# Half of the edge-attribute walk moved into the message pass of a four-layer graph network

## The diff under test

In the message pass VectorE does two tiles of the walk at the end of each group, the first 208 of 416, from its own three load buffers; states are held in `aggT[:, 2]`, and loads and stores, four tiles at a time, go on SyncE's queue between the window loads. The walk's own stage does the other 208 tiles in 52 slots, followed by 10 slots without steps; update parts are 8 slots apart and not 18, and the search is placed anew. TensorE's work of the update is ordered by the same slots, and not part by part. The constants of the walk are made ahead of the pass, and some SBUF tiles live longer.

```diff
-STEPS = LANE // STEP_TILES
+UPD_PERIOD = 8
+EARLY = 2 * NG
+STEPS = (LANE - EARLY) // STEP_TILES
+SLOTS_LEFT = (LANE - EARLY) // TG
+ALL_SLOTS = max(SLOTS_LEFT, (NB // 5 - 1) * UPD_PERIOD + 30)
+SEARCH = (3, 6, 24, 44)
+EARLY_BUFS, EARLY_HELD = 3, 4
+LOAD_LAG, STORE_LAG = 3, 6
-UPD_PERIOD = 18
...
+    def early_maxima(self, t):
+        at = (t // TG % EARLY_HELD * TG + t % TG) * 2 * AF
+        return self.aggT[:, 2, at:at + AF]
...
                     sp_bases = []
-                    pipelined(sp, [(fetch_index, 3), (fetch_window, 0)])
+
+                    def load_early(q):
+                        if q >= EARLY_BUFS:
+                            sp.wait_ge(self.attr_summed, (q - EARLY_BUFS + 1) * TG)
+                        attributes = self.a["edge_attr_96"]
+                        sp.dma_start(early_rows[:, q % EARLY_BUFS, :], bass.AP(
+                            attributes.tensor, attributes.offset + q * TG * AF, [[LANE * AF, P], [1, TG * AF]])
+                        ).then_inc(early_in[q % EARLY_BUFS], 16)
+
+                    def store_early(q):
+                        sp.wait_ge(self.attr_summed, (q + 1) * TG)
+                        at = q % EARLY_HELD * TG * 2 * AF
+                        sp.dma_start(by_lane[:, q * TG:(q + 1) * TG, :], self.aggT[:, 2, at:at + TG * 2 * AF].rearrange(
+                            "p (t d) -> p t d", t=TG)).then_inc(early_out[q % EARLY_HELD], 16)
+
+                    def early(i, s):
+
+                        g = i * SLOTS + s
+                        for q in range(g * EARLY // NG // TG, (g + 1) * EARLY // NG // TG if g + 1 < NG else early_batches + 1):
+                            if EARLY_BUFS <= q - LOAD_LAG < early_batches:
+                                load_early(q - LOAD_LAG)
+                            if 0 <= q - STORE_LAG:
+                                store_early(q - STORE_LAG)
+                    for q in range(EARLY_BUFS):
+                        load_early(q)
+                    pipelined(sp, [(fetch_index, 3), (fetch_window, 0), (early, 0)])
...
+                    def early_step(t):
+                        q = t // TG
+                        if t % TG == 0:
+                            dve.wait_ge(early_in[q % EARLY_BUFS], 16 * (q // EARLY_BUFS + 1))
+                            if q >= EARLY_HELD:
+                                dve.wait_ge(early_out[q % EARLY_HELD], 16 * (q // EARLY_HELD))
+                        row = early_rows[:, q % EARLY_BUFS, t % TG * AF:(t % TG + 1) * AF]
+                        if t > 0:
+                            dve.wait_ge(self.attr_maxed, t)
+                        nc.vector.scalar_tensor_tensor(
+                            out=self.early_maxima(t), in0=self.early_maxima(t - 1) if t > 0 else self.attr_lowest[:],
+                            scalar=self.lane_line[:, t:t + 1], in1=row, op0=ALU.min, op1=ALU.max
+                        ).then_inc(self.attr_maxed, 1)
+                        if t > 0:
+                            dve.wait_ge(self.attr_summed, t)
+                        nc.vector.scalar_tensor_tensor(
+                            out=self.early_sums(t), in0=self.early_sums(t - 1) if t > 0 else self.attr_none[:, 0:AF],
+                            scalar=self.attr_carry[:, t:t + 1], in1=row, op0=ALU.mult, op1=ALU.add
+                        ).then_inc(self.attr_summed, 1)
+
+                    def early_steps(i, s):
+                        g = i * SLOTS + s
+                        for t in range(g * EARLY // NG, (g + 1) * EARLY // NG):
+                            early_step(t)
...
                         pipelined(dve, [(acc[0], 0), (by_nodes, 5), (acc[1], 0), (hot[0], 4), (hot[1], 4), (acc[2], 0),
-                                        (add, 3), (acc[3], 0)])
+                                        (add, 3), (acc[3], 0), (early_steps, 0)])
...
             def chunk_work(s, work_at):
                 for c in range(len(parts)):
-                    if 0 <= s - UPD_PERIOD * c + 2 < 2 * UPD_PERIOD:
-                        work_at(c, s - UPD_PERIOD * c)
+                    work_at(c, s - UPD_PERIOD * c)
...
-                    for c in range(len(parts) + 1):
-                        if c < len(parts):
-                            for b in parts[c]:
-                                multiply(b)
-                            for b in parts[c][0:2]:
-                                base(b)
-                        if c == 0:
+
+                    def update_work(c, d):
+                        b0 = parts[c].start
+                        if -3 <= d < PART - 3:
+                            multiply(b0 + d + 3)
+                        if 10 <= d < 10 + PART:
+                            base(b0 + d - 10)
+                        if 24 <= d < 24 + PART:
+                            turn(b0 + d - 24)
+                    for s in range(-3, ALL_SLOTS):
+                        if s == SEARCH[0] + 2:
                             spread_heads()
...
-                        if s == 50:
+                        if s == SEARCH[2]:
                             dve.wait_ge(level_in[0], 16 * NB)
                             not_over(SLICES, levels[:], slice(0, NB), within)
...
-                        if s == 88:
+                        if s == SEARCH[3]:
                             dve.wait_ge(level_in[1], 16 * NB)
                             not_over(SLICES, levels[:], slice(0, NB), within)
...
-                    for s in range(LANE // TG):
-                        for t in range(s * TG, (s + 1) * TG):
+                    for s in range(ALL_SLOTS):
+                        for t in range(EARLY + s * TG, min(EARLY + (s + 1) * TG, LANE)):
                             step(t)
                         chunk_work(s, update_work)
                         search(s)
```

More of the change, by code:

```diff
@@ L650, in load, with lane_attributes, early_sums @@
             engine.dma_start(tile, source, allow_slow_non_contiguous=True).then_inc(sem, 16)
+    def lane_attributes(self, layer):
+        self.attr_states = self.nc.dram_tensor("attr_states", [P * LANE + P, 2 * AF], F32).ap()
+        self.attr_carry = self.sb("attr_carry", [P, LANE], ctx=layer)
+        self.attr_none = self.sb("attr_none", [P, 2 * AF], ctx=layer)
+        self.attr_lowest = self.sb("attr_lowest", [P, AF], ctx=layer)
+        self.attr_cleared, self.attr_maxed, self.attr_summed = (self.sem(f"attr_{k}") for k in (
+            "cleared", "maxed", "summed"))
+    def early_maxima(self, t):
+        at = (t // TG % EARLY_HELD * TG + t % TG) * 2 * AF
+        return self.aggT[:, 2, at:at + AF]
+    def early_sums(self, t):
+        at = (t // TG % EARLY_HELD * TG + t % TG) * 2 * AF
+        return self.aggT[:, 2, at + AF:at + 2 * AF]
     def sum_pass(self, name, table, width, window_table, window_width, attention, ahead=None):
@@ L666, in sum_pass @@
         tile_added = self.events(*(f"tile_added{t}" for t in range(TG)))
+        early_in = [self.sem(f"early_in{k}") for k in range(EARLY_BUFS)]
+        early_out = [self.sem(f"early_out{k}") for k in range(EARLY_HELD)]
+        early_batches = EARLY // TG
+        by_lane = self.attr_states[0:P * LANE, :].rearrange("(p t) d -> p t d", t=LANE)
         with ExitStack() as ctx:
+            early_rows = self.sb("early_rows", [P, EARLY_BUFS, TG * AF], ctx=ctx)
             index = self.sb(f"{name}_index", [P, SLOTS, TG], I32, ctx)
@@ L699, in _ @@
                     sp_bases = []
-                    pipelined(sp, [(fetch_index, 3), (fetch_window, 0)])
+                    def load_early(q):
[20 more added lines that the diff above has]
+                    pipelined(sp, [(fetch_index, 3), (fetch_window, 0), (early, 0)])
+                    for q in range(early_batches + 1 - LOAD_LAG, early_batches):
+                        load_early(q)
+                    for q in range(early_batches + 1 - STORE_LAG, early_batches):
+                        store_early(q)
+                    for k in range(EARLY_HELD):
+                        sp.wait_ge(early_out[k], 16 * len(range(k, early_batches, EARLY_HELD)))
                 @block.gpsimd
@@ L775, in of_tile @@
                         return lambda i, s: stage(i, s, t)
+                    def early_step(t):
[21 more added lines that the diff above has]
+                            early_step(t)
+                    nc.vector.memset(self.attr_lowest[:], -FLT).then_inc(self.attr_cleared, 1)
+                    nc.vector.memset(self.attr_none[:], 0.0).then_inc(self.attr_cleared, 1)
+                    nc.vector.tensor_scalar(self.attr_carry[:], self.lane_line[:], 0.0, None, ALU.is_gt
+                                            ).then_inc(self.attr_cleared, 1)
+                    dve.wait_ge(self.attr_cleared, 3)
                     acc = [of_tile(accumulate, t) for t in range(TG)]
@@ L880, in update_and_attributes @@
             "multiplied", "based", "relued", "stats", "aggregated", "root", "inverted", "centred", "added"))
```

(97 more changed lines are left out.)

## The program it belongs to

```python
# layer 0: messages and their sums per destination, then the node update
msg_in = jnp.concatenate([x[row], x[col]], axis=-1)
messages = jax.nn.relu(msg_in @ W_msg + b_msg)
aggregated = jax.ops.segment_sum(messages, col, num_segments=x.shape[0])
h = jax.nn.relu(jnp.concatenate([x, aggregated], axis=-1) @ W_upd + b_upd)
# ... then a layer norm with gamma and beta, added to x
# layer 1: sum, largest and mean of 96 attributes over the edges of each node, then an MLP
out1 = jax.ops.segment_sum(edge_attr, col, num_segments=n)
cnt = jax.ops.segment_sum(jnp.ones((edge_attr.shape[0], 1), edge_attr.dtype), col, num_segments=n)
out2 = jax.ops.segment_max(edge_attr, col, num_segments=n)
out3 = out1 / jnp.maximum(cnt, 1.0)
h = jnp.concatenate([x, out1, out2, out3, u[batch]], axis=1)
h = jax.nn.relu(h @ W1 + b1) @ W2 + b2
```

## Baseline

| | us |
|---|---|
| median of 3 runs | 2814.63 (2811.62 to 2823.35) |
| the profiled execution | 2818.79 |
| its span | 2817.2 |
| VectorE busy | 1426.5 (51%) |
| GpSimd busy | 1467.7 (52%) |
| TensorE matmuls busy | 1159.6 (41%) |
| first and last gather of the message pass start at | 96.3, 726.4 |
| first and last walk instruction on line 1179 start at | 755.9, 1000.4 |

### Profiler output for the unedited kernel

The page is one execution under the profiler, slowest core; times in us unless marked ns, Lnnn a source line. Parts: engine busy times, 40 slices in busy tenths (PEclk is TensorE's granted clock), DMA queues, the critical chain, the costliest instruction groups (busy, mean ns, idle before and its releaser), DMA issues. The chain is left out here.

```text
span 2817.2 us, 19840 instructions
## 1 busy us (share of the span) xinstructions
PE 1159.6 (41%) x4862; PEld 835.6 (30%) x4862; DVE 1426.5 (51%) x3661; ACT 452.4 (16%) x920; POOL 1467.7 (52%) x1472
## 2 busy tenths in 40 slices
PE   6457776676856539999800000000015111111104
PEld 4356666566633325565500000000003000000003
DVE  4255565565799933222154684756653333333341
ACT  3011111111101101111200000000022332222231
POOL 3556666666253330100175767667243777777733
PEclk9688888988856559999955555555556555555557
DMA  4566666666677730000054665656314655555543
GB/s 127 168 180 199 193 200 190 197 194 191 176 268 261 250 107 16 14 10 8 20 174 146 204 217 167 213 159 210 135 52 134 209 194 191 182 180 180 184 158 98
DMA packets 210401, 447.75 MB, mean 159 GB/s; under 512 B 46661, under 2 KB 119226, under 8 KB 210287
## 3 DMA queue, kind: packets, MB, share of 16 engines
q1 hardware_dynamic: 140345, 260.41, 26.5%
q0 software_dynamic: 69136, 185.22, 24.2%
q10 hardware_dynamic: 806, 0.87, 0.1%
HBM read 276.43 MB, written 169.68 MB: 158 GB/s over the span
## 5 line engine op out<-in xcount | busy, mean ns | idle before, releaser
L711 POOL DMA_INDIRECT msg_rows<-message_source_table,msg_index x416 | 401.4, 965 | 241.0 <-issue 116.8
L2123 POOL DMA_INDIRECT best_rows<-message_source_table,lane_source x416 | 430.1, 1034 | 167.5 <-issue 125.6
L1797 POOL DMA_INDIRECT att_rows<-att_table,lane_source x416 | 406.0, 976 | 181.1 <-issue 123.4
L2234 DVE SCALAR_TENSOR_TENSOR best_state<-best_state,lane_line,best_ps_rows 128x256 f32<-128x256 f32 x416 | 199.8, 480 | 381.5 <-DVE best_state L2234 186.4
L841 PE MATMUL msg_ps_sum<-msg_by_edge,msg_rows 128*128 128x128 f32 x1664 | 247.8, 309 | 190.6 <-DVE aggT L771 162.7
L841 PEld LDWEIGHTS msg_ps_sum<-msg_by_edge,msg_rows 128*128 128x128 f32 x1664 | 233.8, 221 | 220.2 <-issue 218.0
L1829 PE MATMUL att_ps_upto<-ident,att_largest 128*4 128x128 f32 x1 | 0.4, 373 | 633.7 <-DVE att_largest L1894 633.7
L1916 DVE SCALAR_TENSOR_TENSOR aggT<-aggT,lane_carry,att_rows 128x260 f32<-128x260 f32 x388 | 190.4, 491 | 124.8 <-DVE aggT L1916 56.8
L2148 ACT ACTIVATE best_ps_rows<-best_rows,lane_weight 128x256 f32<-128x256 f32 x416 | 179.2, 466 | 416.6 <-DVE best_state L2234 280.2
L2182 PE MATMUL best_ps_self<-w_selfT,hT 128*125 128x256 f32 x100 | 51.7, 671 | 466.5 <-remote 309.5
L771 DVE TENSOR_TENSOR aggT<-aggT,msg_ps_sum 128x256 f32 x416 | 172.5, 415 | 133.5 <-remote 95.7
(11 more groups left out here) (317 smaller groups left out, 2106.4 us busy)
## 6 DMA issues: line engine op xcount, KB each, us to landing
att_states<-aggT SPq DMA_DIRECT2D x104, 528.0 KB
msg_window<-message_window_table SPq DMA_DIRECT2D x416, 128.0 KB
best_states<-best_state SPq DMA_DIRECT2D x104, 512.0 KB
attr_states<-attr_work SPq DMA_DIRECT2D x26, 768.0 KB
attr_states<-aggT SPq DMA_DIRECT2D x26, 768.0 KB
attr_work<-in_edge_attr SPq DMA_DIRECT2D x36, 384.0 KB
msg_line<-place_line SPq DMA_DIRECT2D x52, 256.0 KB
msg_rows<-message_source_table,msg_index POOLq DMA_INDIRECT x416
```

The costliest lines, as they stand in the source:

```text
L711: nc.gpsimd.indirect_dma_start(rows[:, s, t, :], None, table, bass.IndirectOffsetOnAxis(ap=index[:, s, t:t + 1], axis=0)).then_inc(self.ro ...
L1797: nc.gpsimd.indirect_dma_start(rows[:, t % ring, :], None, self.attention_table, bass.IndirectOffsetOnAxis(ap=self.lane_source[:, t:t + 1] ...
L2123: nc.gpsimd.indirect_dma_start(rows[:, g % SLOTS, t, :], None, table, bass.IndirectOffsetOnAxis(ap=self.lane_source[:, g * TG + t:g * TG + ...
L2234: nc.vector.scalar_tensor_tensor(out=state[:, g % STATE_BUFS, t, :], in0=before, scalar=self.lane_line[:, n:n + 1], in1=weighed_row(n), op ...
```

## On the chip

Change in run time: +4.8%.

The changed kernel takes 2948.52 us (median of 10 runs, 2931.75 to 2973.94), the kernel before 2814.96 (median of 10). The ratio is 1.0483, with a 95% interval of 1.0448 to 1.0518: slower by 4.8%, where I had forecast 1.3% faster.

What follows compares the result with a forecast made beforehand. The prediction took VectorE to bound the stage after the message pass and transfers to pace the pass. From 2815 us it took 95 for moved tiles, added 17 of waiting and 40 of transfers: 2777 us, range 2722 to 2830.

Steps and rivals of the forecast that it cites:

- that fits its idle time: Message pass: four more short VectorE instructions a group, 0.9 us on a 6.09 us period, were taken to fit VectorE's idle time.
- The transfers' load, 40 us: Message pass: 72 KB more for each gather was estimated to add 0.1 us to each of 416 gathers, 40 us.
- the other side of the bet: Message pass: all added transfer time lengthens gathers, 92 us not 40; kernel near 2835 us; slower was given 0.15.
- the 117.5 us: Message pass: VectorE's wait for a remote event before the addition, taken as waiting for gathered rows, so transfers pace the pass.
- The own stage, forecast to gain 78 us: Stage after the message pass, bounded by VectorE: 95 us of walk moved out, less some 17 us of new waiting.
- The 95 us for 208 tiles: Walk's own stage: moving 208 tiles out, two instructions each at 0.23 us, takes 95 us off VectorE's path.
- the waiting on the search, 17 us: Walk's own stage: VectorE will wait some 17 us because search levels get less time than their gathers need.
- the two levels, 50 - 36 and 50 - 45: Search in the own stage: each level needs about 50 us for 25 gathers; their 13 and 16 slots give 36 and 45.
- The sum: Whole kernel: 2815 us before, less 95 for moved tiles, plus 17 waiting and 40 transfers, gives 2777 us.

## Afterwards

### Why the prediction was wrong

**The main cause.** The kernel became slower because in nearly every two groups of the message pass (45 times) VectorE stands still until a load of attributes has landed that SyncE orders too late. SyncE takes its queue in order, and the load of four tiles stands in it behind an index transfer that waits for VectorE's addition, the addition in the very round of VectorE's loop at whose end VectorE needs the load. So the addition's end, the index transfer, four window loads (2.21 us to issue) and the load's own flight (3.95 us from its order at 505.69 us to the first use at 509.64) lie one behind the other on the pass's path: 6.63 us of standing still at one place, 313.9 us in all before the early maxima. The pass's gathers, first to last, took 823.7 us and not 630.1. With nothing but the load ordered two groups earlier (below: with the loads in time) this wait was 11.0 us, the gathers took 639.5 us and the kernel 2767.95 us, 0.981 of the time before. With the load left at its group but put ahead of the index transfer the kernel took 2769.39 us; with it behind the index transfer but ahead of the four windows, 2786.38.

VectorE's waits before its accumulations and its additions were 133.5 + 130.1 = 263.6 us before. With the early maxima as a third place they are 379.7 us in the changed kernel and 183.4 with the loads in time: there the added work fills idle time, here a new wait comes on top of it. TensorE's granted clock in the pass followed: 0.84 before, 0.76 in the changed kernel (its summing matmuls on line 930 took a mean of 343 ns, before 309), and 0.87 with the loads in time (314 ns). The lower clock came and went with the wait; how much of the added 184 us runs through the slower matmuls was not taken apart.

The Trainium skill says in "DMA: Bandwidth & Descriptors", section "Anatomy of one DMA — SWDGE (gpsimd) path", that any semaphore wait of a DMA happens on the issuing sequencer before dispatch. That section tells of GpSimd's transfers; the traces agree for SyncE's: the index transfer starts 0.07 us behind VectorE's addition. The windows and the load, which do not wait for that addition themselves, start only behind it, at a mean DMA share of 0.58.

**The step that failed.** I said of VectorE's added instructions in the pass, 0.9 us on a period of 6.09 us, "that fits its idle time", and priced the transfers by their bytes only. I never asked when SyncE would order the loads against when VectorE would need them; that wait stood in the sum at nothing, and it made the gathers, first to last, 823.7 - 639.5 = 184 us longer than with the load ordered two groups earlier. The 0.9 us were right as far as they go: with the loads in time VectorE is busy 437.04 of 630 us, where it was busy 361.43 before, and the period is hardly longer. But room for work says nothing of when its data comes. It could be read off the code: in SyncE's slot g the load is the last of three stages, and the first, the index transfer, waits for `added` of group g - 4. VectorE adds three groups ahead, so it adds group g - 4 in its round g - 7, and the load ordered in slot g is used at the end of round g - 7.

**The transfers' load, 40 us.** I took the pass to be paced by how busy the transfer engines are and the other side of the bet to be all of their added time, 92 us, going into the gathers. With the loads in time the DMA share of the pass rose from 0.65 to 0.76 and the gathers' spacing from 630/414 = 1.52 us to 630/409 = 1.54 us, that is 416 x 0.02 = 8 us; first to last they took 9.4 us longer. With the loads behind the first three left out, 9.6 MB fewer, the kernel took 2762.19 us, which can't be told from 2767.95. So this term was four to five times too large, and my strongest way to the other side wasn't the one that came. Nor was VectorE waiting "mostly" before the addition, as I read the 117.5 us: the accumulations had 133.5 us of waiting beside the addition's 130.1.

Another 13.2 us came where no term of mine looked, between the last gather and the first walk instruction of the own stage: 42.5 us with the loads in time, 29.3 before. The early steps of nine groups, 9 x 4 x 0.23 = 8.3 us, fall behind the last gather, and there VectorE had waited only 1.6 us in the pass's accumulations before.

**The own stage, forecast to gain 78 us.** Its walk got 68.1 us shorter (244.7 to 176.6 us); with the loads in time 67.2. The 95 us for 208 tiles, at 0.23 us an instruction, rest on a VectorE that is hardly ever idle, as it was before. Now the stretch of 192 us around the walk has 149.98 us of work. I had put the waiting on the search, 17 us (my own figures for the two levels, 50 - 36 and 50 - 45, make 19); 95 - 68.1 = 27 us came. VectorE's waits between the first and the last walk instruction bear that out: 30.1 us, before 3.8. The longest waits of VectorE in the changed kernel's own stage (955 to 1147 us; what, for what, us in all, times, longest) show them spread out; of the four the third stands behind the walk and the fourth ahead of it:

```profile
DVE x L1291 <- remote: 9.3, 1, 9.3
DVE search_below L1313 <- DMA search_levels<-head_table,search_at: 8.7, 1, 8.7
DVE attr_work L1393 <- PE attr_ps_ends L1173: 4.4, 1, 4.4
DVE attr_work L1256 <- DMA attr_work<-in_edge_attr: 4.1, 1, 4.1
```

The search's levels account for 8.7 us, half of what I gave them. I had priced a level at the 42.3 us of busy time that 25 gathers took before; in the changed kernel they were faster:

```profile
L1096 POOL DMA_INDIRECT search_levels<-head_table,search_at x25 | 36.8, 1472 | 42.3 <-DVE search_at L1345 35.0 <-issue 7.3
...
L1096 POOL DMA_INDIRECT search_levels<-in_dst,search_at x25 | 25.1, 1004 | 23.1 <-DVE search_at L1360 15.7 <-issue 7.3
```

The longest, 9.3 us, is a piece of the update that waits for something the profile doesn't name, and some others of the update wait for TensorE or ScalarE. The parts of the update now follow each other 8 slots apart and not 18; that this is why they wait was not tried.

**The sum.** 2777 us, 0.987 of the time before, was the forecast of another kernel, the one whose loads come in time: it takes 2768, or 0.981 of the 2826.71 us that the kernel before took beside it. Its profiled execution starts the walk 22.7 us later (778.4 for 755.7), and has a walk 67.2 us shorter and a remainder 7.2 us shorter, the cause of which stays open. Two errors, of 17 us in the pass and 11 in the stage, partly cancel there, so it is in part luck that the forecast comes near even that kernel. The wait that the change in fact brought had no place in the sum.

### What to carry to other kernels

Work that is moved into idle time needs two checks, not one: whether there is room for it, and whether the in-order queue that feeds it reaches its load early enough. For each new load, write down what its queue waits for ahead of it and in which step the consumer produces that; if the step is that of the use, the load's whole latency is on the path, however idle the transfer engines are. Where a profile shows every engine emptier than before, look for the one wait that names a transfer, and order that transfer earlier before you touch its size.

### What the runs showed of the hardware that was not expected

Transfers had more room here than I took from their share. In the pass with its loads in time 230 GB/s moved at a DMA share of 0.76, beside 193 at 0.65 before, and GpSimd's gathers kept their spacing within 0.02 us.

The search's gathers on GpSimd were longer where VectorE was never idle. The 25 gathers from the head table took 1693 ns each before, with VectorE busy in all 49 us around them, and 1472 ns in the changed kernel (36.75 of 44 us); the 25 of the next level took 1627 ns (48 of 48 us) and 1004 ns (20.17 of 33). The DMA share fell along with it, from 0.81 to 0.64 and from 0.80 to 0.48. In the pass, with 416 walk instructions added to VectorE, gathers took a mean of 973 ns (loads in time), 965 before. The Trainium skill has in "SBUF — State Buffer", section "Who interferes with whom", that a VectorE instruction with two SBUF inputs contends with a GpSimd instruction that reads SBUF; the walk's instructions have two. The longer gathers of the search agree with it and those of the pass hardly show it; whether VectorE or the fuller transfer engines made them longer, no run here takes apart.
